# A combination stage that sums input rows and bias in PSUM and lets VectorE's first multiply-add take its addend there

## The diff under test

TensorE now multiplies the identity by the tile's rows of `x` and adds the bias product to the same PSUM columns; each tile signals by itself. VectorE begins with the multiply-add of expert 2, whose addend is the PSUM tile, and writes the result where the rows of `x` were; its closing addition from PSUM is gone. A new semaphore tells TensorE, two tiles at a time, that PSUM columns have been read. TensorE's matmuls of a group now also wait for the group's loads.

```diff
@@ TensorE
                     pe.wait_ge(s_gT, g + 1)
-                    if g:
-                        pe.wait_ge(s_sum, g)
+                    pe.wait_ge(c.s_load[g % NB], 16 * (EXPERTS + 1) * (g // NB + 1))
                     for u in range(GT):
-                        last = nc.tensor.matmul(ps_b[:, u * D:(u + 1) * D], gT[:, u * P:(u + 1) * P], b2[:], start=True, stop=True)
-                    last.then_inc(s_bias, 1)
+                        if g and u % 2 == 0:
+                            pe.wait_ge(s_freed, (g - 1) * GT + min(u + 2, GT))
+                        nc.tensor.matmul(ps_b[:, u * D:(u + 1) * D], c.ident[:], buf[g % NB][:, EXPERTS, u, :], start=True, stop=False)
+                        nc.tensor.matmul(ps_b[:, u * D:(u + 1) * D], gT[:, u * P:(u + 1) * P], b2[:], start=False,
+                                         stop=True).then_inc(s_bias, 1)
@@ VectorE
                     v.wait_ge(c.s_load[g % NB], 16 * (EXPERTS + 1) * (g // NB + 1))
-                    for e in range(BY_ACT, EXPERTS):
+                    for u in range(GT):
+                        v.wait_ge(s_bias, g * GT + min(u - u % 2 + 2, GT))
+                        V.scalar_tensor_tensor(b[:, EXPERTS, u, :], b[:, BY_ACT, u, :], gates[:, g * GT + u, BY_ACT:BY_ACT + 1],
+                                               ps_b[:, u * D:(u + 1) * D], ALU.mult, ALU.add).then_inc(s_freed, 1)
+                    v.drain()
+                    for e in range(BY_ACT + 1, EXPERTS):
                         for u in range(GT):
                             V.scalar_tensor_tensor(b[:, EXPERTS, u, :], b[:, e, u, :], gates[:, g * GT + u, e:e + 1],
                                                    b[:, EXPERTS, u, :], ALU.mult, ALU.add)
                         v.drain()
                     for e in range(BY_ACT):
                         v.wait_ge(s_term, BY_ACT * g + e + 1)
-                        V.tensor_tensor(rows[EXPERTS], rows[EXPERTS], rows[e], ALU.add)
-                        v.drain()
-                    v.wait_ge(s_bias, g + 1)
-                    V.tensor_tensor(rows[EXPERTS], rows[EXPERTS], ps_b[:, 0:GT * D], ALU.add).then_inc(s_sum, 1)
+                        if e:
+                            v.drain()
+                        last = V.tensor_tensor(rows[EXPERTS], rows[EXPERTS], rows[e], ALU.add)
+                    last.then_inc(s_sum, 1)
```

More of the change, by code:

```diff
@@ L2112, in gat_combine @@
         s_gTp, s_gT, s_bias, s_term, s_sum = (c.sem("co_" + n) for n in ("gTp", "gT", "bias", "term", "sum"))
+        s_freed = c.sem("co_freed")
         s_out = [c.sem(f"co_out{i}") for i in range(NB)]
```

## The program it belongs to

```python
out = jnp.zeros_like(x)
for ei in range(NUM_EXPERTS):                                  # 4
    g = jnp.where(topk_i == ei, w, 0.0).sum(-1)                # gate, zero for two of the four
    hh = jax.nn.gelu(x @ W1[ei] + b1[ei], approximate=False)
    out = out + g[..., None] * (hh @ W2[ei] + b2[ei])
return out
...
x = x + _L0_ffn_ref(_layernorm(x, axis=-1)[None], ...)[0]      # the part of the last stage
```

## Baseline

| | |
|---|---|
| time, median of 3 runs | 2287.31 us (2284.33 to 2287.46) |
| profiled execution, its own time | 2293.53 us |
| its span | 2291.5 us |
| mean granted clock of TensorE over the span | 0.871 of full speed |
| gates of groups 0 and 1 ready, VectorE's first multiply-add | at 2171.04 us |
| its last addition of group 1 | starts at 2193.41 us, 2.02 us long |
| VectorE's first multiply-add of group 2 | at 2226.45 us |
| its last addition of group 6 | starts at 2284.86 us, 2.02 us long |

### Its profile

One profiled execution on the slowest core, in us unless ns is written; L12 is line 12 of the kernel. 1 busy time (PEld: TensorE's weight loads), 2 busy tenths in 40 slices (PEclk: granted clock), 3 DMA queues, 4 the chain that ended last, 5 costly groups with the idle time before them and its releaser, 6 DMA issues. The chain is left out here.

```text
span 2291.5 us, 27638 instructions
## 1 busy us (share of the span) xinstructions
PE 1800.1 (79%) x7431; PEld 1251.7 (55%) x7431; DVE 1363.5 (60%) x2600; ACT 889.1 (39%) x1939; POOL 1496.0 (65%) x1515
## 2 busy tenths in 40 slices
PE   4759998988788887876347599999999999961435
PEld 3635565555455554554237477667676776751423
DVE  6547454557777777775668434246456254654578
ACT  2442555645453535444225222332323233221234
POOL 2257777777777777777630577777777777777530
PEclk8879999999989998997675699999999999985555
DMA  5363333354545545446338722232322224244564
GB/s 177 120 230 99 102 102 102 101 141 138 163 135 151 152 132 165 139 144 213 94 96 269 261 43 58 54 87 42 82 58 67 59 57 86 42 117 130 176 196 160
DMA packets 195341, 283.02 MB, mean 124 GB/s; under 512 B 42978, under 2 KB 147395, under 8 KB 193922
## 3 DMA queue, kind: packets, MB, share of 16 engines
q0 software_dynamic: 61328, 115.27, 20.2%
q1 hardware_dynamic: 95458, 121.11, 16.1%
q10 hardware_dynamic: 38416, 44.96, 5.9%
HBM read 195.43 MB, written 85.81 MB: 123 GB/s over the span
## 5 line engine op out<-in xcount | busy, mean ns | idle before, releaser
L844 POOL DMA_INDIRECT ag_msg<-xn_tab,step_src x784 | 788.5, 1006 | 270.7 <-issue 218.9
L1793 POOL DMA_INDIRECT edge_rows<-hx_d,gat_src x648 | 628.9, 970 | 207.9 <-issue 203.9
L1109 PE MATMUL ag_ps<-ag_msg,ag_hot 128*128 x1664 | 462.6, 423 | 121.0 <-POOLq L832 78.4
L866 DVE TENSOR_TENSOR acc<-acc,ag_ps 128x257 f32 x832 | 351.5, 422 | 326.8 <-PE ag_ps L1109 208.6
L1109 PEld LDWEIGHTS ag_ps<-ag_msg,ag_hot 128*128 128x128 f32 x1664 | 325.0, 207 | 254.6 <-issue 210.8
L1969 PE MATMUL ex_psF<-co_rows 128*128 128x448 f32 x896 | 346.1, 544 | 32.8 <-DMA ex_b<-in_b_dram 24.8
L1981 PE MATMUL ex_psY<-co_rows 128*128 128x256 f32 x1568 | 345.4, 381 | 7.3 <-ACT co_rows L2028 7.2
L1284 ACT ACTIVATE gat_self<-iota_row,step_nloc 128x128 f32<-128x128 f32 x832 | 254.4, 388 | 247.3 <-PE ag_ps L1109 128.1
L1907 DVE TENSOR_TENSOR hi_one_low<-hi_numbers,hi_low 128x2048 bf16<-128x2048 f32 x64 | 146.3, 2286 | 307.5 <-PE hi_ps L1988 307.4
L1981 PEld LDWEIGHTS ex_psY<-co_rows 128*128 128x128 f32 x1568 | 295.7, 190 | 54.1 <-ACT co_rows L2028 15.1
L1969 PEld LDWEIGHTS ex_psF<-co_rows 128*128 128x128 f32 x896 | 169.3, 191 | 192.4 <-issue 150.5
(11 more groups left out here) (377 smaller groups left out, 2011.8 us busy)
## 6 DMA issues: line engine op xcount, KB each, us to landing
y_d<-co_rows ACTq DMA_DIRECT2D x28, 896.0 KB, 4.2
co_rows<-y_d SPq DMA_DIRECT2D x28, 896.0 KB, 10.6
ag_msg<-xn_tab,step_src POOLq DMA_INDIRECT x784
xnT<-base_d SPq DMA_DIRECT2D x7, 1792.0 KB, 11.8
edge_rows<-hx_d,gat_src POOLq DMA_INDIRECT x648
base_d<-xnT ACTq DMA_DIRECT2D x7, 1024.0 KB, 6.2
sums_d<-edge_rows SPq DMA_DIRECT2D x5, 1344.0 KB, 4.8
xg<-in_x_dram SPq DMA_DIRECT2D x7, 896.0 KB, 5.5
```

What stands on the lines that cost most here:

```text
L844: pool.indirect_dma_start(msg[:, q, u, 0:D], None, c.xn_tab, bass.IndirectOffsetOnAxis(ap=t.idx[:, at:at + 1], axis=0)).then_inc(s_g[q], 16)
L866: V.tensor_tensor(own, own, bank[u % BANKS][:, 0:ROWW], ALU.add).then_inc(s_acc, 1)
L1109: nc.tensor.matmul(bank[u % BANKS][:, 0:ROWW], hot[:, k, u, :], ring[:, ds(places[u - u0], ROWW)], start=True, stop=True).then_inc(s_mm, 1)
L1793: pool.indirect_dma_start(G[:, j % RING, w, :], None, c.hx_d, bass.IndirectOffsetOnAxis(ap=plan.idx[:, at + w:at + w + 1], axis=0)).then_i ...
```

## On the chip

The kernel now needs 2.4% more time.

| | before | after |
|---|---|---|
| time, median of 8 runs each | 2287.39 us | 2341.86 us (2337.82 to 2347.38) |
| ratio of the times | | 1.0243 (95% interval 1.0227 to 1.0258) |
| profiled execution: its own time, its span | 2293.53, 2291.5 us | 2336.93, 2335.0 us |
| gates of groups 0, 1 ready to gates of groups 2 to 6 ready | 2171.09 to 2226.41 = 55.3 us | 2159.74 to 2228.98 = 69.2 us |
| gates of groups 2 to 6 ready to the end of the span | 65.1 us | 106.0 us |

"Ready" is the start of TensorE's first transposes. The stage became 13.9 + 40.9 = 54.8 us longer, and the medians differ by 54.5 us.

A forecast was written before the change was run, and what follows sets the result against it. TensorE at clock 0.5 was to pace the last stage at about 15.3 us per group; plus 24 us for five late groups and plus 7 for two early ones made plus 31, 2318 us, range 2286 to 2322.

The forecast's parts named there:

- VectorE sets the pace before, and the removed addition saves it 2 us per group: Last stage: VectorE closes a seven-tile group every 12.00 us; without one 2.02 us addition, about 9.9 us.
- At the lower clock TensorE takes over the pace: Last stage at clock 0.50: TensorE needs about 15.3 us per group for matmuls, transposes and ScalarE's copy, more than VectorE.
- Twenty-eight matmul records take 12.7 us, since fourteen took 6.33 us: TensorE's matmuls per group in the last stage: seven added identity products, two records each, priced at the bias products' rate.
- Start, copy and tail: Last stage: 2.6 us to the first matmul, 0.9 us copy per group, about 7.9 us from last matmul to last sum.
- The two early groups lose 14 us, 7 of them hidden in VectorE's wait for the rows that GpSimd gathers: First two groups of the last stage: 38.5 us against 24.4 us, 7.0 us absorbed by the wait, leaving plus 7.
- The five late groups: Last five groups of the last stage: 84.4 us against 60.4 us, plus 24.
- The clock might rise in bursts of 12.7 us; then 2285 us: Last stage: clock rises in first group, TensorE needs 8.4 us, VectorE paces at 9.9 us; not-slower chances 0.09 and 0.16.

## Review

### Why the prediction was wrong: the direction held, the price of a mixed stream of matmuls did not

The forecast was 2318 us with a range up to 2322; the measured time is 2341.86 us, against 2287.39 us before.

The main cause of the measured outcome is that the change puts 128-row identity products in between 4-row bias products on TensorE, whose clock stays at 1.2 GHz with them. TensorE then needs 18.7 us for a group of seven tiles where VectorE took 12.0 us before and 9.9 us would do now. The number that shows it: with the bias product padded to 128 rows by zeros, everything else of the change kept, the kernel took 2287.22 us, ratio 0.9995 (0.9974 to 1.0015) to before, where the change took 1.0243. The loss was taken off by the height of that one product. It has two parts of about the same size. The last stage took 175.3 us with the change. With both products 4 rows high, so without changes of height but still at the lower clock, it took 148.3 us, 27.0 us less (one run). With the bias product padded, where the clock rose too, it took 118.9 us, another 29.4 us less; before the change it took 120.4 us.

Point by point:

- *VectorE sets the pace before, and the removed addition saves it 2 us per group.* Right. With the identity product left out VectorE's period was 9.89 us instead of 12.00, and the kernel took 2285.05 us, ratio 0.9981 (0.9966 to 0.9995).
- *At the lower clock TensorE takes over the pace.* Right. VectorE waits 75.6 us for the products in the last stage, and the chain of waits runs through TensorE's matmuls.
- *Twenty-eight matmul records take 12.7 us, since fourteen took 6.33 us.* This is the step that failed: the term of the sum was mis-sized. A record is one matmul entry of the profile, two for each product. The burst of a group took 16.1 us. The rate was measured on a stream in which every record is 4 rows high, and the new stream changes height fourteen times per group. Each change costs 0.30 us: a product takes 1.15 us in the mixed stream and 0.85 us where both products are 4 rows high, and with every second tile's order reversed, which takes away 6 of the 14 changes, the burst shrank by 1.8 us and the kernel took 2332.15 us. The miss is 16.1 - 12.7 = 3.4 us per group, 24 us over seven groups; the forecast loss was 31 us, the measured one 54.5. With both products 4 rows high, the stream whose rate the sum had used, the kernel took 2321.21 us in one run, 3 us from the forecast. The range ended 4 us above the forecast and left no room for a costlier product.
- *Start, copy and tail.* Right: transposes and copy stand 2.6 us ahead of the first matmul as before, and the last sum ends 7.7 us after the last matmul (2322.74 to 2330.41) where 7.9 were taken.
- *The two early groups lose 14 us, 7 of them hidden in VectorE's wait for the rows that GpSimd gathers.* The hiding held, and that wait of 7.0 us is gone. The loss was larger by the same term: 13.9 us stayed visible, not 7. The five late groups cost 40.9 us, not 24.
- *The clock might rise in bursts of 12.7 us; then 2285 us.* It did not: in 15 us of which TensorE was busy 14.39, the granted clock was 0.50. It was rightly held less likely, but no reason was given beyond the 6.3 us bursts of 4-row products in the profile before, which had not raised it. With both products 128 rows high the clock rose within the first burst (products from 0.85 to 0.43 us apart), and the kernel took 2286.82 us in one run. With both 4 rows high, at the same 0.85 us apart, bursts of 12.2 us left it at 0.50, and so did the order with 8 changes of height instead of 14. So the rows of the operands made the difference in this stage, and zeros in them do not keep the clock down, as the padded product shows. What it is about the 4-row products was not told apart. Nor is 128 rows enough by itself: in the kernel before, from 2150 to 2160 us, TensorE was busy 10.00 of 10 us with 128-row products of only 25 columns, and the granted clock was 0.50.

Two places of the Trainium skill bear on this. "TensorEngine Tiling (Array Packing)", section "Key Properties", says that changing the tiling mode, not just the tile, drains TensorE. No run here shows the mode that a 4-row operand runs in; if it is a row-tiled one, the trace agrees: the first weight load of a product waits for the matmuls before it exactly where the height changes, at 0.30 us each. "TensorE: Matmul & The Clock Gate", section "What's actually happening", says that the clock is set by how busy TensorE has been recently. Taken as the busy time of this profile, that does not fit the changed kernel, where TensorE was busy 14.39 of 15 us at 0.50; the measurement decides.

Why does even the padded kernel gain nothing, when VectorE has 2.1 us less to do per group? The five late groups save 10.5 us, but VectorE's first multiply-add now stands behind the transposes, ScalarE's copy and two tiles of products: it waits 6.33 us, and 1.6 us more for the next two pairs in the first group. The late part shrank by 65.1 - 62.3 = 2.8 us. The early part still ends on the wait for the gathered rows (3.6 us there) and took 56.6 us against 55.3. The net 1.5 us is too small to show in the ratio's interval.

### What to carry to other kernels

Before work is moved to TensorE beside products of few rows, price it by a stream of the same mix of heights, not by the rate of the stream that is there: a change between 4 and 128 rows cost 0.30 us, a third of a product. A product of few rows next to full ones is worth padding to full height with zeros (in one operand, while the other holds finite numbers); it cost nothing more per record here (0.43 us at the lower clock either way), and with it the clock rose. And where an engine's last addition becomes its first operation's operand, its start moves behind the producer: over only five groups that ate most of the 2.1 us per group that were saved.

### What the runs showed of the hardware that was not expected

- A change between a 128-row and a 4-row stationary operand left the next weight load uncovered: 0.30 us per change at the clock of 0.50. Loads between operands of the same height, of 4 or of 128 rows, were covered: products of both kinds came 0.85 us apart where the mixed ones came 1.15 us apart.
- TensorE kept the lower clock through stretches with 13.95 and 14.39 of 15 us busy, with all or half of the products 4 rows high, and ahead of this stage through 10.00 of 10 us busy with 128-row products of 25 columns, as this window of the kernel before shows (length, TensorE busy, the granted clock, DMA share, GB/s).

```profile
2150.00:2160.00 10.00, 10.00 (x49) 0.50 1.10 332
```

- With all products of the stage 128 rows high and 256 columns long, 124 rows of one operand being zeros or not, the clock rose to 1.00 within the first burst of each part of the stage; it fell once for about 3 us around a wait of 2.1 us between bursts (0.83 granted on the mean from 2250 to 2260 us with the padded product).
- A multiply-add of 128 x 256 with its addend in PSUM took no longer on VectorE than with all in SBUF: 2.82 against 2.86 us for seven.
